# Two loops written out: a graph attention layer and a gated graph network with straight-line engine programs

## The diff under test

The three loops of the gated stage and the two of the attention stage are replaced by Python loops, which write every iteration out. The order of the work, the tiles and the semaphores are the same. TensorE's path for an adjacency with a rest keeps its loop. GpSimd's loop stays.

```diff
     def tensor(pe):                       # attention
-        steps(0, 0, range(6), True)
-        with pe.Fori(0, BATCHES // 2 - 1) as pair:
-            for u in range(2):
-                steps(2 * pair + u, u, range(6, NT), True)
-                steps(2 * pair + u + 1, 1 - u, range(6), True)
-        steps(BATCHES - 2, 0, range(6, NT), True)
-        steps(BATCHES - 1, 1, range(NT), False)
+        for b in range(BATCHES):
+            steps(b, b % 2, range(NT), b < BATCHES - 1)

     def scalar(act):                      # attention
-        steps(0, 0, range(NT), True)
-        steps(1, 1, range(NT), True)
-        steps(2, 0, range(6), True)
-        with act.Fori(1, BATCHES // 2 - 1) as pair:
-            for u in range(2):
-                steps(2 * pair + u, u, range(6, NT), True)
-                steps(2 * pair + u + 1, 1 - u, range(6), True)
-        steps(BATCHES - 2, 0, range(6, NT), True)
-        steps(BATCHES - 1, 1, range(NT), False)
+        for b in range(BATCHES):
+            steps(b, b % 2, range(NT), b < BATCHES - 1)

     def tensor(pe):                       # gated
             turn(0, 0)
-            with pe.Fori(0, PAIRS - 1) as pair:
-                for j in range(1, TURNS):
-                    turn(pair, j)
-                turn(pair + 1, 0)
+            if with_rest:
+                with pe.Fori(0, PAIRS - 1) as pair:
+                    for j in range(1, TURNS):
+                        turn(pair, j)
+                    turn(pair + 1, 0)
+            else:
+                for pair in range(PAIRS - 1):
+                    for j in range(1, TURNS):
+                        turn(pair, j)
+                    turn(pair + 1, 0)
             for j in range(1, TURNS):
                 turn(PAIRS - 1, j)

     def scalar(act):                      # gated; vector(dve) the same with dve
         turn(0, 0)
-        with act.Fori(0, PAIRS - 1) as pair:
-            for j in range(1, TURNS):
-                turn(pair, j)
-            turn(pair + 1, 0)
-        for j in range(1, TURNS):
-            turn(PAIRS - 1, j, last=(j == TURNS - 1))
+        for n in range(1, TURNS * PAIRS):
+            turn(*divmod(n, TURNS), last=(n == TURNS * PAIRS - 1))
```

## The program it belongs to

```
# attention, with mask = adj
h  = x @ W
e  = leaky_relu(h@a1 [rows] + h@a2 [columns], 0.2) * mask
h2 = elu(softmax(e, axis=2) @ h + beta * h)
x  = layernorm(x + h2)

# gated network, with in_mat = out_mat = adj
h = x
for _ in range(3):
    a  = adj @ h ;  av = concat([a, a])
    z  = sigmoid(lin(av, w3) + lin(h, u3))
    r  = sigmoid(lin(av, w4) + lin(h, u3))
    hv = tanh(lin(av, w5) + lin(r * h, u5))
    h  = (1 - z) * h + z * hv
out = layernorm(x + h)
```

## The kernel as it stood

| | before |
|---|---|
| time, median of 3 runs | 1470.81 us (1469.14 to 1471.9) |
| profiled execution: its own time / its span | 1470.35 us / 1468.6 us |
| TensorE busy | 1415.4 us (96%), 7301 matmuls |
| VectorE busy | 1021.4 us (70%) |
| ScalarE busy | 756.2 us (51%) |
| instructions in the profile | 20652 |
| DMA, mean over the span | 76 GB/s |
| instruction queues q8 and q14 | 52 packets, 0.85 MB and 42 packets, 0.34 MB |
| mean granted clock of TensorE | 0.987 |

### Its profile

One profiled execution on the slowest core, in us unless ns is written; L12 is line 12 of the kernel. 1 busy time (PEld: TensorE's weight loads), 2 busy tenths in 40 slices (PEclk: granted clock), 3 DMA queues, 4 the chain that ended last, 5 costly groups with the idle time before them and its releaser, 6 DMA issues.

```text
span 1468.6 us, 20652 instructions
## 1 busy us (share of the span) xinstructions
PE 1415.4 (96%) x7301; PEld 1186.8 (81%) x7301; DVE 1021.4 (70%) x2116; ACT 756.2 (51%) x1287; POOL 45.9 (3%) x45
## 2 busy tenths in 40 slices
PE   4899999999999999999999999999999999999995
PEld 3899999999877777787777787777787777778774
DVE  4699977787737766677766677776667767545566
ACT  3889899898834434434334443334444333433332
POOL 0000000000000000000000000000000000000000
PEclk8899999999999999999999999999999999999998
DMA  6021311110252232324322342432233242001212
GB/s 214 30 73 44 101 57 57 44 44 30 85 130 57 66 76 70 107 74 128 94 74 72 78 115 58 143 87 69 76 86 111 62 138 60 12 22 29 58 53 64
DMA packets 110270, 111.87 MB, mean 76 GB/s; under 512 B 35936, under 2 KB 98144, under 8 KB 108256
## 3 DMA queue, kind: packets, MB, share of 16 engines
q1 hardware_dynamic: 109536, 110.15, 26.7%
q10 hardware_dynamic: 640, 0.52, 0.1%
HBM read 55.06 MB, written 31.46 MB: 59 GB/s over the span
## 4 chain that ended last, share of the span: by engine, by line
PE 88%; DVE 7%; issue 2%; ACT 1%; DMA 1%; POOL 0%; SPq 0%; POOLq 0%; ACTq 0%; DVEq 0%
PE upper L1077 27%; PE lower L1059 25%; PE lower L1077 17%; PE upper L362 9%; PE upper L323 4%; PE lower L335 3%; PE lower L343 2%; DVE logits L575 1%; DVE logits L569 1%; PE upper L304 1%; DMA x_in<-in_x_dram 1%; DVE cand L1366 0%; DVE adjT_hi L560 0%; DVE cand L1364 0%; DVE adj_rows L1369 0%
## 5 line engine op out<-in xcount | busy, mean ns | idle before, releaser
L1059 PE MATMUL lower<-adjT_hi,state_hi 128*128 128x512 f32 x768 | 304.9, 397 | 7.6 <-issue 5.0
L1059 PE MATMUL lower<-adjT_hi,state_lo 128*128 128x512 f32 x768 | 304.6, 397 | 0.0
L1350 DVE SCALAR_TENSOR_TENSOR reset<-reset,adj_rows 128x512 f32<-128x512 f32 x96 | 66.4, 691 | 168.4 <-ACT reset L1208 168.4
L1059 PEld LDWEIGHTS lower<-adjT_hi,state_hi 128*128 128x128 f32 x768 | 144.8, 189 | 44.4 <-issue 5.7
L1059 PEld LDWEIGHTS lower<-adjT_hi,state_lo 128*128 128x128 f32 x768 | 144.9, 189 | 35.7
L1172 ACT ACTIVATE aT_hi<-lower 128x512 fp32r<-128x512 f32 x96 | 57.2, 596 | 221.5 <-PE lower L1059 221.5
L1077 PE MATMUL upper<-aT_lo,gate_hi 128*128 128x512 f32 x384 | 151.8, 395 | 0.0
L1077 PE MATMUL upper<-aT_hi,gate_lo 128*128 128x512 f32 x384 | 151.7, 395 | 0.0
L1077 PE MATMUL upper<-aT_hi,gate_hi 128*128 128x512 f32 x384 | 151.7, 395 | 0.0
L1227 ACT ACTIVATE cand<-lower,bias 128x512 f32<-128x512 f32 x96 | 66.1, 688 | 137.7 <-DVE adj_rows L1369 103.6
L1198 ACT ACTIVATE adj_rows<-upper,bias 128x512 f32<-128x512 f32 x96 | 66.1, 688 | 132.7 <-PE upper L1077 129.9
(11 more groups left out here) (141 smaller groups left out, 3226.1 us busy)
## 6 DMA issues: line engine op xcount, KB each, us to landing
state_rows<-late_rows SPq DMA_DIRECT2D x256, 64.0 KB, 2.0
state_rows<-x_rows SPq DMA_DIRECT2D x8, 1024.0 KB, 7.2
adj_rows<-x_turned_rows SPq DMA_DIRECT2D x64, 128.0 KB, 3.4
x_in<-in_x_dram SPq DMA_DIRECT2D x7, 1024.0 KB, 5.6
x_rows<-x_rows SPq DMA_DIRECT2D x7, 1024.0 KB, 6.5
adj_rows<-late_rows SPq DMA_DIRECT2D x112, 64.0 KB, 2.0
out_dram<-x_rows SPq DMA_DIRECT2D x7, 1024.0 KB, 4.5
mixed_rows<-mixed SPq DMA_DIRECT2D x12, 512.0 KB, 2.6
```

The costliest lines, as they stand in the source:

```text
L1059: last = nc.tensor.matmul(lower[q][:, :], w, m, start=(i == 0), stop=(i == len(prods) - 1))
L1350: nc.vector.scalar_tensor_tensor(out=reset[:, o, :], in0=reset[:, o, :], scalar=1.0, in1=hT[s][:, o, half(c)], op0=ALU.add, op1=ALU.mult). ...
```

## Expected

TensorE, busy in 96% of the span, was taken to bound the kernel. From 1470.8 us, 9.8 us for the gated stage and 1.0 us for the attention stage were subtracted: 1460.0 us, 1456.5 to 1465.0 in 8 of 10 cases.

## Timing with the edit

Run time went down by 0.64%.

| | before | after |
|---|---|---|
| median of 6 runs | 1471.01 us (1469.14 to 1471.9) | 1461.6 us (1460.18 to 1462.38) |
| span of the profiled execution | 1468.6 us | 1459.4 us |
| TensorE busy | 1415.4 us | 1413.4 us |
| instruction queues q8 and q14 | 52 and 42 packets | 60 and 37 packets |

The ratio of after to before is 0.9936, 95% interval 0.9925 to 0.9946: 9.4 us faster.

A forecast was written before the change was run, and what follows sets the result against it.

The forecast's parts named there:

- The gated stage, 9.8 us: TensorE's gated loop: two jumps back cost 5.4 and 4.4 us by missing matmuls, together 9.8 us, saved by straight-line code.
- The second gap: Gated stage, ahead of the adjacency matmul at 975.6 us: 2.5 us, put down to a candidate, claimed for TensorE's jump back.
- The attention stage, 1.0 us: Attention stage: jumps cost little; 1 us given for TensorE's wait near ScalarE's only jump back.
- the wait of 0.6 us: Attention stage: TensorE waits once for 0.6 us for a high part from ScalarE, near ScalarE's only jump back.
- Code that used to be repeated is now new all the way, and might stall: Written-out loops: new code must be fetched all the way; doubted, since long loop bodies showed no stall over 258 us.
- The forecast of 1491 us: Slower side: each of 18 turns from the gated loop pays a 1.7 us fetch stall, 31 us more less 11 saved.

## Looking back

### Why the prediction was right

The forecast was 1460.0 us (1456.5 to 1465.0) and faster with a chance of 0.90; measured were 1461.6 us against 1471.0 us. The main cause is the one that it named: TensorE's own loop in the gated stage, whose two jumps back went to code that had to be fetched again: the two branch instructions took 5.9 and 5.1 us, where a jump of TensorE without a gap took 0.2 us, and within each the instruction queue started a packet. TensorE is the engine that bounds the kernel, and it stood still for 3.3 and 2.5 us of this. The prediction named the jumps; that the stall is a fetch is what the runs added. With only that loop written out the kernel took 1460.9 us against 1471.0 us; with all loops but that one written out it took 1470.5 us.

1. *The gated stage, 9.8 us, from 23 and 19 matmuls missing in the two windows with a gap, at 0.233 us each.* Right. With that loop alone written out the stage took 9.6 us less (1047.39 to 1037.80 us). Counting matmuls was the step that made the size right: the gaps in the table of waits, 3.3 and 2.5 us, give 5.8 us, and the rest is TensorE at its low clock behind each gap, where eight matmuls started 0.42 to 0.43 us apart instead of 0.23.

2. *The second gap, which the profile put down to a candidate of ScalarE, belongs to the jump.* Right. The candidate had long been there, and in the kernel with the loop put back, where ScalarE and VectorE have no loops at all, the gap at this place is named issue, 3.1 us. A releaser that was done long before is a guess of the profile.

3. *The attention stage, 1.0 us, from ScalarE's jump.* Small by about half: ScalarE stood 2.4 us at its jump, and the stage, after its start, got 1.65 us shorter in the traces. The forecast went by the wait of 0.6 us; the count that served it in the gated stage would have given about 2 us here too (148 matmuls in 260 to 280 us before, 165 after, 0.12 us each). The size is no accident of one trace: from the first `wa_hi` matmul of the second batch to the first matmul of the gated stage it took 347.4 and 348.0 us in the two kernels that keep the attention loops and 345.7 to 345.8 us in the six without. That it is ScalarE's jump is read from its place in the trace; no run wrote that loop out alone. TensorE's own two jumps there were free (0.25 and 0.22 us for the branches, and no gap at them). The prediction passed over this, though it speaks against its plain picture that a jump of TensorE costs something.

4. *Code that used to be repeated is now new all the way, and might stall.* It doesn't. Windows of straight-line code in the gated stage have 429 or 430 matmuls in 100 us, as the loop bodies had. And in the gated stage it is no more code than before: with TensorE's gated loop alone written out the busier instruction queue moved 49 packets, with the loop 52, since the loop's code was fetched anew for every iteration. The rise to 60 packets with the full change comes from the attention loop, whose code had been held (no packet between 169.1 and 361.4 us in the kernel before). The forecast of 1491 us for this side took its price, 1.7 us, from the wait at the start of the gated stage and called it a fetch stall. It isn't one: for 0.7 us TensorE waited for ScalarE's last `adjT_hi`, then it read the flag that tells whether the adjacency has a rest, which took 0.83 us, and no code packet started between 397.0 and 416.1 us.

5. *What was missing.* 1.7 us came back at the start of the gated stage. Behind the wait of 1.7 us there, which both kernels have, TensorE started nine matmuls 0.33 to 0.43 us apart in the changed kernel, and ran at full clock in the kernel before. That makes 7.9 us of the 9.6 us. It explains why the full change is no faster than the one loop alone (1461.6 and 1460.9 us, each about 0.993 of before). In the profiles taken, the two kernels with TensorE's attention loop have the full clock there (stage start at 408.5 and 409.9 us), and the six with that loop written out have the low one (405 to 407.2 us). The mean clock of all runs, 0.988 in the six of the changed kernel and 0.989 to 0.991 in the four with the one loop written out, speaks against mere chance in two profiles. Whether it is the loop or the few microseconds of earlier start stays open.

What the prediction had not seen is the condition. A jump back costs TensorE time only where the code that it goes to is no longer held. In the gated stage a loop of one turn (about 380 instructions, 22 jumps) took 1460.6 us and one of four turns (about 1500, 4 jumps) 1460.5 us, both without a gap and with 28 and 37 packets of instructions instead of 60. A loop of five turns (about 1880) took 1467.4 us and fetched 65 packets, and the loop of six in the kernel before (about 2250) has the two gaps. The free loop of the attention stage has about 1500. With eleven turns (about 4130 instructions, one jump) the kernel took 1465.6 us with one gap of 3.3 us, so the gap goes with the jump and not with the length of the body. The limit lies between 1500 and 1880 instructions of TensorE in this kernel.

The Trainium skill, page "Runtime: NRT & Kernel Launch", section "Instruction fetch mechanics", says that code is fetched in blocks of 16 KiB, 256 instructions, that TensorE has room for 2048 instructions, and that a taken branch to code outside what is held forces a fetch, a reason to unroll. The trace agrees on the block: 0.98 MB in 60 packets is 16.3 KB each, and 14990 TensorE instructions in 60 packets are 250 each. It agrees on the fetch too, as told above. The same section puts what is held at two blocks, and there the runs differ: two blocks are 512 instructions, and TensorE jumped back over about 1500 without a gap. Its room of 2048 instructions fits better with the loops of 1500 and 2250, but a loop of 1880 already missed. An estimate from the page's block size and from the position of the loops in the program: the loop of 1880 touches nine blocks, more than eight, and that of 1500 touches seven. The trace has nine packets for each repeat of the loop of 1880. No run here moved a loop by itself to show that this is the reason.

With five turns two of the three gaps were 1.1 us and one 3.3 us. All three jumps fetched code; at the short gaps the packet started 1.0 us after the branch began, at the long ones of all kernels 2.7 to 3.8 us after it. What holds it back is not settled. Nor is it settled what ScalarE holds: its attention loop of about 270 instructions in the trace stood for 2.4 us at its jump, its gated loop of 257 went on 0.3 us after each jump, and no other length was tried.

### What to carry to other kernels

If the engine that bounds a kernel runs a hardware loop, look at the start of each iteration in its timeline for a gap named issue (or put down to something long done), and count the instructions completed in equal windows to get its full price, slow clock included. The cure isn't to write all out: make the body of that engine's loop short enough to be held (1500 instructions of TensorE here), or write out that one loop; with the four other loops written out and this one kept, the kernel took 1470.5 us against 1471.0 us. Compare the packets of the instruction queues: a loop that is held moves few packets for the instructions that it runs (28 against 60 here).

### What the runs showed of the hardware that was not expected

- TensorE jumped back 22 times for nothing that can be measured over 380 instructions, and 4 times over 1500, and paid at every jump over 1880, 2250 and 4130. The branch took 0.2 us in the first two, 3.8 to 6.2 us in the others.
- How long TensorE stood at a jump to code that had to be fetched went with the time from the branch to the start of the fetch: 1.1 us of gap where it was 1.0 us, 2.5 to 3.6 us of gap where it was 2.7 to 3.8 us.
- A gap of 2.5 to 3.6 us at a jump was followed by seven to thirteen matmuls at the low clock (0.42 to 0.43 us apart instead of 0.23); gaps of 1.1 us were not.
- After a wait of the same length, 1.7 us, at the start of the gated stage, the clock stayed full in two kernels and fell in six.
